# Stacks loaded head by head, each set of three copies in one transfer, and the rotary spread moved ahead of the later stacks

## The chip, the cores and the metric

The program runs on all eight cores of one Trainium2 chip, each core working for itself; there is no exchange between cores. The metric is the device time of one execution on the slowest core, in microseconds, as the median of several executions. A profile shows one execution on the core with the longest span.

## What is computed

The input is `resid`, four sequences of 1,024 tokens with 128 features. Four layers follow one another. Each normalises `x` over the features, puts the result through a mixer and, beside it, through a feed-forward part, and adds mixer(xn) * silu(ffn(xn)) to `x`. The mixers are a selective state-space scan, a linear attention, a softmax attention with 16 heads of 8 features over all keys (the plain attention here), and a causal softmax attention with 16 heads of 8 features whose queries and keys are rotated by position and put through a gelu (the rotary attention). The feed-forward parts are mixtures of experts with 16, 160, 16 and 8 experts. Only the last two layers are touched. Cut to their core:

```
dot  = einsum('bqhs,bkhs->bhqk', queries, keys)      # third layer, no mask
out  = softmax(dot) @ values ; out @ W_unify + b_unify

scores = einsum('bhqd,bhkd->bhqk', q, k) * scale     # fourth layer
scores = where(causal, -inf, scores)
out  = softmax(scores) @ v ; out @ wo + bo

y = sum over the chosen experts of weight * (silu(g) * u) @ down
```

## The kernel before, in words

Two cores share a sequence. Features lie on the 128 partitions, tokens along the rows. Until the last layer each core computes everything for its 1,024 tokens; in the last one it takes 512 queries of its own (every second block of 128) against all keys.

For attention, queries and keys in float32 are split by `Split` (L1774) into three bfloat16 parts, whose products together carry float32's accuracy. The scores of a head are one matmul whose contraction runs over nine blocks of 8 rows: each of three parts of the queries with each of three parts of the keys. Its operands are the **stacks** `kst` and `qst` (`Stacks`, L1819): 72 rows by 16 heads by tokens, and three further rows for the row maxima. In `qst` the 24 rows of the three query parts stand three times below one another; in `kst` each key part (8 rows) stands three times, then the next part. To get from features on partitions to this layout, `Split.sync_move` (L1804) stores the parts to scratch in DRAM with heads and features exchanged, and `load_keys` and `load_queries` read them back. They work by groups of four heads (GH = 4): a key copy is one transfer of 8 rows, a query copy one of 24 rows, a row being the four heads' tokens next to each other (8 KB; 4 KB for the rotary queries). Nine key and three query transfers make one group, each counted on the group's semaphore.

The layer has two stages. In the projection stage (`project_plain` L1886, `project_rotary` L1959) SP stores the parts and loads the first group; the others compute projections, split, and the router's choice of experts. A barrier of all engines ends it. In the attention stage (`attend`, L2178) the order of all work is written out ahead by `attention_order` (L2110), and every engine follows the same list. First come the matmuls that find each row's maximum ("find", L2311): PE writes a tile into a ring of three banks, DVE reduces it (L2407, L2402), POOL splits the maximum of a head into three parts (L2271 to L2276), PE turns them, DVE copies them (L2396), and POOL moves them into `qst` by a small transfer (L2284). The scores (L2326), the exponentials on ACT (L2367) and the sums (L2343) follow four heads behind. In between lie the experts: gate and up matmuls (L1702), the product with the router's weight on POOL (L1770), and the down matmul (L1717) two blocks later. In the plain stage POOL's first product stands in the list just ahead of the move of head 4's maxima; in the rotary stage the first two of 34 blocks are shared ones and need no weight, and the ninth block's gate matmul comes just after the first tile of head 5.

POOL's product needs `wide`, the router's weights spread over partitions. After the first two tiles PE and ACT write the weights as rows, SP stores them to a table in DRAM (`sync_store`, L1479) and reads the table back with each row repeated (`spread`, L1490: 16 transfers of 256 KB in the plain stage, 8 of 128 KB in the rotary one). SP's own list in the attention stage is: the two masks (rotary only), the second group of stacks, the store of the rows once they are written, the third and fourth group, the spread once the store has landed, and the expert weights that were not loaded before (rotary only: seven transfers, in blocks of four; the first two come in the projection stage). All these transfers go through SP's one queue.

Lines that the change and the prediction touch:

```
pe.wait_ge(stacks.loaded[h // GH], stacks.count)   # L2309, before the first tile of heads 1, 5, 9, 13
self.router.wait_wide(pool)                        # L1766, before POOL's first product
```

Of the kernel before, what the change touches and what calls it, by code (L numbers as in the profile page):

```python
# [17 lines left out]
BATCHES, L = 4, 1024  # L18
# [17 lines left out]
NH, HD = 16, 8  # L36
GH = 4
KT = L // P
NPART = 3
ROWS = NPART * NPART * HD  # L40
# [26 lines left out]
class Steps:  # L67


    def __init__(self, eng, sem, base=0):  # L70
        self.eng, self.sem, self.base, self.n = eng, sem, base, 0
# [26 lines left out]
def load(eng, sem, pairs):  # L98

    for dst, src in pairs:  # L100
        eng.dma_start(dst, src).then_inc(sem, 16)
# [712 lines left out]
class LinearWeights:  # L814
# [16 lines left out]
    def wait(self, eng):  # L831
        eng.wait_ge(self.loaded, 16 * len(self.loads))
# [941 lines left out]
class Split:  # L1774
# [29 lines left out]
    def sync_move(self, sp, stacks):  # L1804

        ready = (self.hi, self.mid, self.lo)
        for a in range(NPART):
            for j, n in enumerate(self.sizes):
                sp.wait_ge(ready[a][j], 1)
                dst = bass.AP(self.scratch[j].tensor, a * HD * NH * n, [[n, NH], [NH * n, HD], [1, n]])  # L1810
                sp.dma_start(dst, self.parts[j][:, a, :]).then_inc(self.stored[a][j], 16)
        for a in range(NPART):
            sp.wait_ge(self.stored[a][1], 16)
            stacks.load_keys(sp, 0, a)
            sp.wait_ge(self.stored[a][0], 16)
        stacks.load_queries(sp, 0)


class Stacks:  # L1819
# [4 lines left out]
    def __init__(self, io, sb, sem, scratch, queries):  # L1824
        self.io, self.scratch, self.queries = io, scratch, queries
        self.k = sb("kst", [ROWS + NPART, NH, L], BF16)
        self.q = sb("qst", [ROWS + NPART, NH, queries], BF16)
        self.loaded = [sem(f"stacks{hg}") for hg in range(NH // GH)]
        self.ones_in = sem("ones_in")
        self.count = (NPART + NPART * NPART) * 16  # L1830

    def load_queries(self, queue, hg):

        heads, queries, rows = slice(hg * GH, (hg + 1) * GH), self.queries, NPART * HD
        src = bass.AP(self.scratch[0].tensor, hg * GH * queries, [[NH * queries, rows], [1, GH * queries]])
        for b in range(NPART):
            queue.dma_start(self.q[b * rows:(b + 1) * rows, heads, :].rearrange("r h t -> r (h t)"), src
                            ).then_inc(self.loaded[hg], 16)

    def load_keys(self, queue, hg, part):  # L1840

        heads = slice(hg * GH, (hg + 1) * GH)
        src = bass.AP(self.scratch[1].tensor, (part * HD * NH + hg * GH) * L, [[NH * L, HD], [1, GH * L]])
        for b in range(NPART):
            rows = slice((part * NPART + b) * HD, (part * NPART + b + 1) * HD)
            queue.dma_start(self.k[rows, heads, :].rearrange("r h t -> r (h t)"), src).then_inc(self.loaded[hg], 16)

    def load(self, queue, hg):

        self.load_queries(queue, hg)  # L1850
        for part in range(NPART):
            self.load_keys(queue, hg, part)

    def sync_ones(self, sp):
        sp.dma_start(self.k[ROWS:ROWS + NPART, :, :], self.io["ones_rows"]).then_inc(self.ones_in, 16)
# [322 lines left out]
def attend(nc, io, tag, vst, stacks, num, den, causal, router, side, scale=1.0, queries=L, accs=None, lead=LEAD_PLAIN):  # L2178
# [4 lines left out]
    chunks, NG = queries // CH, NH // GH  # L2183
# [5 lines left out]
    tiles = []  # L2189
# [9 lines left out]
    with stage(nc, "a" + tag) as (sb, ps, sem):  # L2199
# [32 lines left out]
        def head_of(n):  # L2232

            it, hh = divmod(n, GH)
            return it // NG, it % NG * GH + hh

        with nc.Block() as block:
            @block.sync
            def _(sp):
                def store(it):  # L2240
                    qc, hg = divmod(it, NG)
                    sp.wait_ge(acc_read, it + 1)
                    for hh in range(GH):
                        row = (hg * GH + hh) * HD
                        for i, dst in enumerate((num, den)):
                            sp.dma_start(dst[row:row + HD, qc * CH:(qc + 1) * CH],
                                         accs[32 * hh + HD * i:32 * hh + HD * (i + 1), it % 2, :]
                                         ).then_inc(acc_out[it % 2], 16)

                if causal:  # L2250
                    load(sp, hide_in, [(hide[:, :], io["hide"])])
                    load(sp, mask_in, [(mask[:, :, :], io["mask"])])
                stacks.load(sp, 1)
                router.sync_store(sp)
                for hg in range(2, NG):
                    stacks.load(sp, hg)
                router.spread(sp)
                side.load(sp, EARLY_PARTS, len(side.w_in))
                for e in order:
                    if e[0] == "sum" and e[2] == KT - 1:  # L2260
                        store(e[1])
                for i in range(2):
                    sp.wait_ge(acc_out[i], STORES * (NPASS // 2))
# [30 lines left out]
            @block.tensor  # L2294
            def _(pe):
                def find(i):
                    what, n, tile = entry = finds[i]
                    ring.wait_free(pe, entry)
                    slot = ring.bank(entry)
                    if what == "turn":  # L2300
                        pe.wait_ge(mparts_ready, n + 1)
                        pe.transpose(slot.bitcast(BF16)[0:NPART * QC, 0:P],
                                     mparts[:, n % GH, :, :].rearrange("p a k -> p (a k)"), identb[:, :]
                                     ).then_inc(ring.filled, 1)
                        return
                    qt, half, k0, k1 = tile
                    qc, h = head_of(n)
                    if tile == tiles[0] and qc == 0 and h % GH == 0:
                        pe.wait_ge(stacks.loaded[h // GH], stacks.count)  # L2309
                    q0 = qc * CH + qt * P  # L2310
                    mm = pe.matmul(slot[:, 0:k1 - k0], qst[0:ROWS, h, q0:q0 + P], kst[0:ROWS, h, k0:k1],  # L2311
                                   start=True, stop=True)
                    mm.then_inc(ring.filled, 1)

                def scores(it, g, hh):
                    qc, h = head_of(it * GH + hh)
                    n = (it * KT + g) * GH + hh
                    if g == 0:
                        pe.wait_ge(mrow_in[hh], 16 * (it + 1))
                        if causal and it == 0:  # L2320
                            pe.wait_ge(mask_in, 16)
                    if n >= NSC:
                        pe.wait_ge(prob_ready, n - NSC + 1)
                    lo = lows[g]
                    slot = score[:, n % NSC, :]
                    mm = pe.matmul(slot[:, 0:CH - lo], kst[:, h, g * P:(g + 1) * P], qst[:, h, qc * CH + lo:(qc + 1) * CH],  # L2326
                                   start=True, stop=True)
                    if causal:
                        mm = pe.matmul(slot[:, 0:P], identb[:, :], mask[:, g % HALVES, :],
                                       start=False, stop=True, skip_group_check=True)  # L2330
                    mm.then_inc(score_mm, 1)

                def add_up(it, g):
                    h0 = it % NG * GH
                    pe.wait_ge(prob_ready, (it * KT + g + 1) * GH)
                    if g == 0 and it > 0:
                        pe.wait_ge(acc_read, it)
                    elif g == 0:

                        router.wait_rows(pe)  # L2340
                    lo = lows[g]
                    for hh in range(GH):
                        mm = pe.matmul(acc[32 * hh:32 * hh + 32, lo:CH], vst[:, g, h0 + hh, :], prob[:, g % 2, hh, lo:CH],  # L2343
                                       start=(g == 0), stop=(g == KT - 1), skip_group_check=True)
                    mm.then_inc(av_mm, 1)

                pe.wait_ge(stacks.ones_in, 16)
                for e in order:
                    if e[0] == "find":
                        find(e[1])  # L2350
                    elif e[0] == "score":
                        scores(*e[1:])
                    elif e[0] == "sum":
                        add_up(*e[1:])
                    elif e[0] == "gate":
                        side.tensor(pe, ring, e[1])
                    elif e[0] == "rows":
                        router.tensor_turn(pe, (side.acc, acc))
# [449 lines left out]
```

## Time and profile before

| what | us |
|---|---|
| median of two runs (1231.71 to 1248.54) | 1240.12 |
| the profiled execution's own time | 1235.0 |
| its span, on the slowest core | 1232.9 |
| shortest span of a core in it | 1195.2 |
| PE busy | 1069.8 (87%) |
| DVE busy | 708.0 (57%) |
| ACT busy | 511.0 (41%) |
| POOL busy | 269.5 (22%) |
| DMA, bytes moved on the core | 48.65 MB |

The span runs from the first to the last instruction of that core; the execution's own time is 2.1 us longer. The third layer runs from about 657 to 998 us of the span, the fourth from there to the end. The times in the rows below are microseconds from the span's start. "DMA share" is the mean busy share of the core's 16 DMA engines. SP's rows are the issues of transfers, not their duration.

### The profile page before, as it was taken

The numbers are of one execution on the slowest core, as the hardware profiler recorded it, in microseconds if no ns is written. First come the engines' busy times: TensorE is split into PE (matmuls) and PEld (weight loads), VectorE is DVE, ScalarE is ACT, GpSimd is POOL, SyncE is SP. The second block draws the span as 40 slices with busy tenths as digits, with TensorE's granted clock in tenths as the row PEclk, the third lists the DMA queues.
The fourth block names the chain that finished last, engine by engine and source line by source line (L and its number), as shares of the span: only waits on it lengthen the run. The fifth ranks groups of instructions, "written<-read, shape, count | busy, mean of one in ns | idle before, by whom it ended". The sixth has DMA issues, their size and how long they took to land. (4 is left out here: it accounts for less than half of the span.)

```text
span 1232.9 us, 12620 instructions; the slowest of 8 cores (1195.2 to 1232.9 us)
## 1 busy us (share of the span) xinstructions
PE 1069.8 (87%) x4002; PEld 426.2 (35%) x4002; DVE 708.0 (57%) x1215; ACT 511.0 (41%) x879; POOL 269.5 (22%) x409
## 2 busy tenths in 40 slices
PE   7797888799999999999996539999999676599995
PEld 4332222356333344434444102323332142244432
DVE  4668888777232333433334536888895274477633
ACT  4364555531424333343334015666667341044451
POOL 1335665350000000000000112233322010343421
PEclk8866888988888899999998557999999887899998
DMA  4301000030700000000004770000000147600000
GB/s 119 71 0 27 0 1 0 1 121 4 240 1 0 1 1 1 1 1 1 1 0 114 131 154 2 5 6 5 7 7 8 29 139 127 223 1 6 6 5 16
DMA packets 20986, 48.65 MB, mean 39 GB/s; under 512 B 8497, under 2 KB 11306, under 8 KB 18546
## 3 DMA queue, kind: packets, MB, share of 16 engines
q1 hardware_dynamic: 19384, 47.68, 15.4%
q8 instruction: 32, 0.52, 0.2%
q0 software_dynamic: 1536, 0.16, 0.1%
q14 instruction: 34, 0.28, 0.1%
HBM read 42.93 MB, written 3.16 MB: 37 GB/s over the span
## 5 line engine op out<-in xcount | busy, mean ns | idle before, releaser
L2367 ACT ACTIVATE a_prob<-a_score 128x512 f32<-128x512 f32 (+3 forms) x384 | 182.7, 547 | 119.8 <-PE a_score L2326 81.2
L1375 DVE TENSOR_TENSOR f_hid<-f_pw,f_sg 128x512 f32<-128x512 f32 x160 | 107.0, 689 | 208.9 <-PE f_pw L1223 107.1
L2407 DVE TENSOR_REDUCE a_mx<-a_ring 128x1 f32<-128x512 f32 x288 | 186.1, 683 | 59.3 <-PE a_ring L2311 57.5
L1316 ACT ACTIVATE f_sg<-f_pg 128x512 f32<-128x512 f32 x162 | 96.2, 597 | 201.4 <-PE f_pg L1263 201.4
L2311 PE MATMUL a_ring<-e_kst,e_qst 72*128 72x512 bf16 x352 | 138.8, 409 | 32.9 <-DMA e_qst<-scratch2q 19.2
L2326 PE MATMUL a_score<-e_qst,e_kst 75*128 75x512 bf16 (+3 forms) x384 | 132.8, 361 | 26.2 <-DMA e_qst<-a_mrow 21.1
L1232 PE MATMUL f_acc<-f_hid,f_late 128*128 128x512 f32 x216 | 115.6, 619 | 0.0
L1263 PE MATMUL f_pg<-xn,f_late 128*128 128x512 f32 x216 | 113.8, 609 | 1.9 <-ACT f_sg L1316 1.9
L1865 POOL MEMSET vst<- 128x2048 f32 x2 | 3.6, 1804 | 419.5 <-POOLq L64 419.5
L2343 PE MATMUL a_acc<-a_prob,vst 128*32 128x512 f32 (+3 forms) x768 | 93.8, 561 | 0.0
L1770 POOL TENSOR_TENSOR e_hid<-e_prod,wide 128x512 f32<-128x512 f32 x48 | 60.9, 1271 | 125.2 <-DVE e_prod L1749 90.1
L2311 PEld LDWEIGHTS a_ring<-e_kst,e_qst 72*128 72x128 bf16 x352 | 35.1, 101 | 142.2 <-DVE a_mx L2407 67.8
L742 POOL TENSOR_TENSOR ms_hc<-ms_hs,ms_c_sb 128x1024 f32<-128x1024 f32 x31 | 72.9, 2353 | 48.1 <-DVE ms_hs L765 48.1
L1740 DVE SCALAR_TENSOR_TENSOR e_sg<-e_th,a_ring 128x512 f32<-128x512 f32 x50 | 34.4, 687 | 83.4 <-ACT e_th L1726 83.4
L1726 ACT ACTIVATE e_th<-a_ring 128x512 f32<-128x512 f32 x50 | 29.9, 597 | 120.3 <-PE a_ring L1702 119.0
L659 PE MATMUL ms_p_y<-ms_hc,ident 128*128 128x512 f32 x124 | 72.7, 716 | 4.1 <-POOL ms_hc L742 2.5
L1702 PE MATMUL a_ring<-xn_own,e_w 128*128 128x512 f32 x136 | 68.8, 629 | 1.9 <-DVE a_mx L2402 1.2
L709 ACT ACTIVATE ms_decay<-delta,a_neg 128x512 f32<-128x512 f32 x64 | 43.9, 687 | 55.2 <-DVE ms_hs L765 55.1
L1263 PE MATMUL f_pg<-xn,e_early 128*128 128x512 f32 x108 | 61.2, 652 | 3.1 <-ACT f_sg L1316 3.1
L2326 PEld LDWEIGHTS a_score<-e_qst,e_kst 75*128 75x128 bf16 x384 | 37.2, 98 | 73.6 <-DMA e_qst<-a_mrow 22.3
L1232 PE MATMUL f_acc<-f_hid,e_early 128*128 128x512 f32 x108 | 62.0, 658 | 0.0
L1263 PEld LDWEIGHTS f_pg<-xn,f_late 128*128 128x128 f32 x216 | 42.1, 195 | 56.0 <-issue 47.6
(357 smaller groups left out, 1448.5 us busy)
## 6 DMA issues: line engine op xcount, KB each, us to landing
e_w<-in_e_w SPq DMA_DIRECT2D x10, 768.0 KB, 15.2
f_late<-in_e_w SPq DMA_DIRECT2D x6, 1152.0 KB, 16.1
wide<-table SPq DMA_DIRECT2D x24, 256.0 KB, 15.4
e_early<-in_e_w SPq DMA_DIRECT2D x3, 1152.0 KB, 12.7
e_kst<-scratch2k SPq DMA_DIRECT2D x36, 64.0 KB
e_qst<-scratch2q SPq DMA_DIRECT2D x12, 192.0 KB
e_kst<-scratch3k SPq DMA_DIRECT2D x36, 64.0 KB
wide<-table SPq DMA_DIRECT2D x16, 128.0 KB, 3.7
```

Of the source, the lines that this page charges most:

```text
L659: mm = pe.matmul(cut(p_y, c), ident[:, :], cut(hc[:, m % BUF, :], c), start=(m % NS == 0), stop=False, skip_group_check=True)
L742: pool.tensor_tensor(hc[:, m % BUF, :], hs[:, m % BUF, :], c_sb[:, m % 2, :], ALU.mult).then_inc(hc_ready, 1)
L1232: pe.matmul(acc[:, :], weight(r, 1), hid[:, k % BUF, :], start=(r == 0), stop=(r == NB - 1)).then_inc(down_mm, 1)
L1263: pe.matmul(pg[:, k % 2, :], weight(r, 0), cut(xn, c), start=True, stop=True).then_inc(gate_mm, 1)
L1316: act.activation(sg[:, k % BUF, :], pg[:, k % 2, :], ACT.Silu).then_inc(sg_ready, 1)
L1375: dve.tensor_tensor(hid[:, k % BUF, :], pw[:, r % QUAD, :], sg[:, k % BUF, :], ALU.mult).then_inc(hid_ready, 1)
L1702: pe.matmul(ring.bank(entry), self.w[:, r, i, :], self.xn[:, c * CH:(c + 1) * CH], start=True, stop=True).then_inc(ring.filled, 1)
L2311: mm = pe.matmul(slot[:, 0:k1 - k0], qst[0:ROWS, h, q0:q0 + P], kst[0:ROWS, h, k0:k1], start=True, stop=True)
L2326: mm = pe.matmul(slot[:, 0:CH - lo], kst[:, h, g * P:(g + 1) * P], qst[:, h, qc * CH + lo:(qc + 1) * CH], start=True, stop=True)
L2343: mm = pe.matmul(acc[32 * hh:32 * hh + 32, lo:CH], vst[:, g, h0 + hh, :], prob[:, g % 2, hh, lo:CH], start=(g == 0), stop=(g == KT - 1), s ...
L2367: act.activation(prob[:, g % 2, hh, lows[g]:CH], score[:, n % NSC, 0:CH - lows[g]], ACT.Exp, scale=scale).then_inc(prob_ready, 1)
L2407: dve.tensor_reduce(mx[:, hh, qt, half:half + 1], slot[:, 0:k1 - k0], AX.X, ALU.max).then_inc(ring.emptied, 1)
```

## The change

`load_keys` and `load_queries` take a first head and a count of heads in place of a group. A set of three copies becomes one transfer: its DRAM side begins with a step of zero and a count of three, its other side is 24 rows of `kst` or 72 of `qst`. So a load of any number of heads is four transfers in place of twelve. The projection stages load the stacks of the first head alone. The attention stages load heads two to four one by one, each with a semaphore of its own, and then the later groups as before. PE waits before the first tile of each of the heads 1 to 4 and of heads 5, 9 and 13. In the plain stage the order of SP's list stays: second group, store of the rows, third and fourth group, spread. In the rotary stage the store and the spread now come ahead of groups two to four.

```diff
@@ -1811,9 +1811,9 @@
                 sp.dma_start(dst, self.parts[j][:, a, :]).then_inc(self.stored[a][j], 16)
         for a in range(NPART):
             sp.wait_ge(self.stored[a][1], 16)
-            stacks.load_keys(sp, 0, a)
+            stacks.load_keys(sp, 0, 1, a)
             sp.wait_ge(self.stored[a][0], 16)
-        stacks.load_queries(sp, 0)
+        stacks.load_queries(sp, 0, 1)
 
 
 class Stacks:
@@ -1825,31 +1825,38 @@
         self.io, self.scratch, self.queries = io, scratch, queries
         self.k = sb("kst", [ROWS + NPART, NH, L], BF16)
         self.q = sb("qst", [ROWS + NPART, NH, queries], BF16)
-        self.loaded = [sem(f"stacks{hg}") for hg in range(NH // GH)]
+        self.loaded = [sem(f"stacks{h}") for h in range(GH)] + [sem(f"stacks{h}") for h in range(GH, NH, GH)]
         self.ones_in = sem("ones_in")
-        self.count = (NPART + NPART * NPART) * 16
-
-    def load_queries(self, queue, hg):
-
-        heads, queries, rows = slice(hg * GH, (hg + 1) * GH), self.queries, NPART * HD
-        src = bass.AP(self.scratch[0].tensor, hg * GH * queries, [[NH * queries, rows], [1, GH * queries]])
-        for b in range(NPART):
-            queue.dma_start(self.q[b * rows:(b + 1) * rows, heads, :].rearrange("r h t -> r (h t)"), src
-                            ).then_inc(self.loaded[hg], 16)
-
-    def load_keys(self, queue, hg, part):
-
-        heads = slice(hg * GH, (hg + 1) * GH)
-        src = bass.AP(self.scratch[1].tensor, (part * HD * NH + hg * GH) * L, [[NH * L, HD], [1, GH * L]])
-        for b in range(NPART):
-            rows = slice((part * NPART + b) * HD, (part * NPART + b + 1) * HD)
-            queue.dma_start(self.k[rows, heads, :].rearrange("r h t -> r (h t)"), src).then_inc(self.loaded[hg], 16)
-
-    def load(self, queue, hg):
-
-        self.load_queries(queue, hg)
+        self.count = (NPART + 1) * 16
+
+    def landed_in(self, h):
+
+        return self.loaded[h] if h < GH else self.loaded[GH - 1 + h // GH]
+
+    def load_queries(self, queue, h, heads):
+
+        queries, rows = self.queries, NPART * HD
+        src = bass.AP(self.scratch[0].tensor, h * queries, [[0, NPART], [NH * queries, rows], [1, heads * queries]])
+        queue.dma_start(self.q[0:ROWS, h:h + heads, :].rearrange("r h t -> r (h t)"), src
+                        ).then_inc(self.landed_in(h), 16)
+
+    def load_keys(self, queue, h, heads, part):
+
+        size = NPART * HD
+        src = bass.AP(self.scratch[1].tensor, (part * HD * NH + h) * L, [[0, NPART], [NH * L, HD], [1, heads * L]])
+        queue.dma_start(self.k[part * size:(part + 1) * size, h:h + heads, :].rearrange("r h t -> r (h t)"),
+                        src).then_inc(self.landed_in(h), 16)
+
+    def load(self, queue, h, heads):
+
+        self.load_queries(queue, h, heads)
         for part in range(NPART):
-            self.load_keys(queue, hg, part)
+            self.load_keys(queue, h, heads, part)
+
+    def wait(self, eng, h):
+
+        if h < GH or h % GH == 0:
+            eng.wait_ge(self.landed_in(h), self.count)
 
     def sync_ones(self, sp):
         sp.dma_start(self.k[ROWS:ROWS + NPART, :, :], self.io["ones_rows"]).then_inc(self.ones_in, 16)
@@ -2250,11 +2257,19 @@
                 if causal:
                     load(sp, hide_in, [(hide[:, :], io["hide"])])
                     load(sp, mask_in, [(mask[:, :, :], io["mask"])])
-                stacks.load(sp, 1)
-                router.sync_store(sp)
-                for hg in range(2, NG):
-                    stacks.load(sp, hg)
-                router.spread(sp)
+                for h in range(1, GH):
+                    stacks.load(sp, h, 1)
+                if causal:
+                    router.sync_store(sp)
+                    router.spread(sp)
+                    for h in range(GH, NH, GH):
+                        stacks.load(sp, h, GH)
+                else:
+                    stacks.load(sp, GH, GH)
+                    router.sync_store(sp)
+                    for h in range(2 * GH, NH, GH):
+                        stacks.load(sp, h, GH)
+                    router.spread(sp)
                 side.load(sp, EARLY_PARTS, len(side.w_in))
                 for e in order:
                     if e[0] == "sum" and e[2] == KT - 1:
@@ -2305,8 +2320,8 @@
                         return
                     qt, half, k0, k1 = tile
                     qc, h = head_of(n)
-                    if tile == tiles[0] and qc == 0 and h % GH == 0:
-                        pe.wait_ge(stacks.loaded[h // GH], stacks.count)
+                    if tile == tiles[0] and qc == 0:
+                        stacks.wait(pe, h)
                     q0 = qc * CH + qt * P
                     mm = pe.matmul(slot[:, 0:k1 - k0], qst[0:ROWS, h, q0:q0 + P], kst[0:ROWS, h, k0:k1],
                                    start=True, stop=True)
```

## Rows read from the trace of the kernel before

**Rows 1.** The page's first part: busy us, share of the span, instructions

```profile
PE 1069.8 (87%) x4002; PEld 426.2 (35%) x4002; DVE 708.0 (57%) x1215; ACT 511.0 (41%) x879; POOL 269.5 (22%) x409
```

**Rows 2.** Waits, whole span: engine line <- releaser, us in total, times, longest

```profile
POOL e_hid L1770 <- DMA wide<-table: 34.9, 2, 24.1
...
PE a_score L2326 <- DMA e_qst<-a_mrow: 21.1, 2, 17.9
...
PE a_ring L2311 <- DMA e_qst<-scratch2q: 19.2, 1, 19.2
...
PE a_e_acc L1717 <- POOL e_hid L1770: 11.7, 2, 11.3
```

**Rows 3.** Timeline, SP, plain stage: start, us, what was issued, count

```profile
673.41 0.53 SPq L1811 DMA_DIRECT2D scratch2k<-p_parts  x1
673.99 4.62 SPq L1846 DMA_DIRECT2D e_kst<-scratch2k  x9
678.65 3.54 SPq L1837 DMA_DIRECT2D e_qst<-scratch2q  x6
...
691.94 0.31 SPq L1486 DMA_DIRECT2D table<-wide  x1
...
703.40 14.34 SPq L1495 DMA_DIRECT2D wide<-table  x16
```

**Rows 4.** Timeline, DVE, the two plain stages' border

```profile
677.92 0.29 DVE L1629 TENSOR_TENSOR e_weight<-e_weight,e_recip 128x128 f32<-128x128 f32 x1
681.05 0.09 DVE L2431 MEMSET a_mx<- 128x32 f32 x1 [2.83 <-PEq L64]
```

**Rows 5.** Timeline, PE, plain attention

```profile
688.57 1.01 PE L2311 MATMUL a_ring<-e_kst,e_qst 72*128 72x512 bf16 x2 [19.16 <-DMA e_qst<-scratch2q]
...
740.39 0.61 PE L2326 MATMUL a_score<-e_qst,e_kst 75*128 75x512 bf16 x1 [17.93 <-DMA e_qst<-a_mrow]
```

**Rows 6.** Timeline, POOL, plain attention

```profile
737.40 1.26 POOL L1770 TENSOR_TENSOR e_hid<-e_prod,wide 128x512 f32<-128x512 f32 x1 [24.06 <-DMA wide<-table]
738.61 0.61 POOL L2284 DMA_DIRECT2D e_qst<-a_mrow  x1
```

**Rows 7.** Timeline, SP, rotary stages

```profile
1013.50 4.35 SPq L1846 DMA_DIRECT2D e_kst<-scratch3k  x9
...
1028.02 0.26 SPq L1486 DMA_DIRECT2D table<-wide  x1
...
1039.42 5.25 SPq L1495 DMA_DIRECT2D wide<-table  x8
```

**Rows 8.** Timeline, PE, rotary attention

```profile
1025.72 0.80 PE L2311 MATMUL a_ring<-e_kst,e_qst 72*128 72x256 bf16 x2 [10.44 <-DMA e_qst<-scratch3q]
...
1059.43 2.08 PE L1717 MATMUL a_e_acc<-e_hid,e_w 128*128 128x512 f32 x2 [11.27 <-POOL e_hid L1770]
...
1074.25 1.96 PE L1702 MATMUL a_ring<-xn_own,e_w 128*128 128x512 f32 x4 [0.37 <-DVE a_mx L2407]
```

**Rows 9.** Stretches, plain: length, busy of each engine, PEclk, DMA share, GB/s

```profile
677.00:680.00 3.00, 0.00 (x0) 0.00 (x0) 1.08 (x5) 0.00 (x0) 0.00 (x0) 0.50 0.53 104
680.00:682.00 2.00, 0.00 (x0) 0.00 (x0) 0.09 (x1) 0.00 (x0) 0.00 (x0) 0.50 0.92 115
676.00:704.00 28.00, 13.77 (x33) 3.73 (x33) 15.11 (x34) 1.17 (x2) 2.96 (x12) 0.50 0.68 125
...
724.00:728.00 4.00, 0.00 (x0) 0.00 (x0) 0.00 (x0) 0.00 (x0) 0.00 (x0) 0.50 1.02 223
729.00:736.00 7.00, 0.00 (x0) 0.00 (x0) 0.00 (x0) 0.00 (x0) 0.00 (x0) 0.50 0.52 156
```

**Rows 10.** Stretch, rotary, expert weights landing

```profile
1056.00:1062.00 6.00, 2.57 (x5) 0.84 (x5) 0.94 (x2) 0.00 (x0) 2.48 (x2) 0.50 1.02 415
```

**Rows 11.** Transfers of the page: issues, KB each, median us to landing

```profile
e_qst<-a_mrow POOLq DMA_DIRECT2D x48, 3.0 KB, 1.7
```

**Rows 12.** Costliest groups of the page: count, busy us, mean ns, idle before

```profile
L2407 DVE TENSOR_REDUCE a_mx<-a_ring 128x1 f32<-128x512 f32 x288 | 186.1, 683 | 59.3 <-PE a_ring L2311 57.5
```

## The prediction

> **What bounds the kernel now.** I read the page's busy times first: PE is busy 87% of the span and DVE about half [rows 1]. A matrix-bound kernel can still lose time where PE stands still, so the list of waits came next. Four of its rows touch what the change edits [rows 2]: PE waits 19.2 us for the first stacks of the plain attention, twice (21.1 us, the longest 17.9) for a row of maxima, and 11.3 us for POOL's product, because POOL waits twice (34.9 us, the longer time 24.1) for the spread table `wide`. Then the timelines around both attention stages, engine by engine, and last the stretch view, for what the DMA engines did in between.
>
> Plain stage. SP issues nine key loads and three query loads for heads 1 to 4 and only then reaches the barrier; loads of the next four heads follow at once [rows 3]. The router's last DVE step starts at 677.92, but the next stage starts on DVE at 681.05 [rows 4], because SP issues until about 680.0. PE starts at 688.57 [rows 5]. The spread (16 transfers) is issued from 703.40 [rows 3] and POOL gets `wide` at 737.40; the move of head 4's maxima is queued behind that product on POOL, and PE's scores of head 4 wait for the move until 740.39 [rows 5, 6]. So the plain stage resumes when the DMA stream of stacks and spread is done, whatever PE did before.
>
> Rotary stage. The same picture, smaller: PE waits 10.4 us for its first stacks, starts at 1025.72, and after other work stands still for 11.27 us until 1059.43 because the spread was issued from 1039.42, behind all stacks [rows 7, 8].
>
> What the stream runs at: while 8-row key copies are moving alone, the DMA engines are busy 0.53 on the mean, about 8 of 16, at 104 GB/s; when 24-row query copies join, 0.92. In the 128- or 64-row spread it is 1.02 at 223 GB/s. Then comes a tail, seven microseconds at 0.52 and 156 GB/s: half the engines are done, the other half still work off what the stacks left them [rows 9]. A copy of 64 KB in 8 rows is thus not cut finer than its 8 rows, although 8 KB rows could be cut: the share follows the count on the outermost level of the copy.
>
> **The change, part by part.** The new copies put a step of zero with count 3 outermost on the DRAM side, and the 8 or 24 rows inside it. By the reading above, such a copy is cut in three: three engines carry all stacks. The rows of before do not show a copy with a small outer count over many rows; the other reading (total rows count) is a rival below. The Trainium skill (DMA: Bandwidth & Descriptors, section Rules for kernel authors) states that a leading zero-step broadcast of c copies confines a DMA to at most c engines; no run here shows it yet. By that rule the sum is the one below; by total rows it would be the rival's.
>
> Rate of one engine, r, not shown for three alone. From above: 415 GB/s at share 1.02, in weights, is 25.4 GB/s for each of 16 [rows 10]. From below: the stacks over 28 us, 125 GB/s at 0.68, give 11.5. The nearest row is the tail, few engines reading the same DRAM rows again and again: 156 / (0.52 x 16) = 18.8 [rows 9]. With three instead of eight there is less to collide, so I take 22, midway from the tail to the ceiling.
>
> Plain stage, bytes on each of the three: a head is 144 rows of 2 KB, 98 kB; a group of four 393 kB.
> - First head: the third key part still waits for the last store (nine loads took 4.62 us where 4.12 is usual, so until about 677.2 [rows 3]). Its copy and the query copy issue at 0.45 us each, SP ends at 678.1, as the router does (677.92 + 0.29). The barrier took 1.0 us after SP, so the stage starts at 679.2 instead of 681.05. Landing: issue at 677.7, 1.7 us as for a small transfer [rows 11], and 66 kB / 22 = 3.0 us: 682.4. PE starts 6 us earlier.
> - Heads 2 to 4: twelve issues (5.3 us of SP instead of nothing for these heads there). Three times 98 kB: 13.4 us, done at 695.4. DVE's eight maxima of a head take 8 x 0.683 = 5.5 us [rows 12], so the heads are needed some 5.5, 11 and 16.5 us after PE's start, from 688 on, and have landed by 687, 691 and 696: the waits on PE cost nothing; all of PE's order is queued behind such a wait, up to 10 us at r = 11.5, and that is covered by the stall below.
> - Groups 2 to 4: 3 x 393 / 22 = 53.6 us, to 749. The store of the rows and the spread lie behind them on the same three engines; the spread's share, 262 kB on each engine at the tail's 18.8, is 13.9 us: `wide` at 763 instead of 737.4. PE resumes 3 us later, 766 instead of 740.4: **+26 us**. The 6 us won at the start are lost in this stall.
> - Ends: r = 25.4 gives 682 + 58 + 10 to 14 = 750 to 754, +13 to +17; r = 11.5 gives 826 to 835, +89 to +98.
>
> Rotary stage: a head is 74 kB on each of the three, a group 295 kB.
> - First head lands at about 1020.5 (SP's keys start at 1013.50 [rows 7], the same steps as above); PE and DVE start some 5 us earlier than 1025.72. The mask for the maxima is issued ahead of heads 2 to 4 and has little before it.
> - Heads 2 to 4: 221 / 22 = 10 us, to 1031.3. The table's store and SP's wait for it are now in front of groups 2 to 4: landed at 1033. The spread, 1 MB at 223 GB/s, 4.7 us, and 1.7 us: `wide` at 1040 instead of 1058. PE asked for its first weighted product at 1059.43 - 11.27 = 1048.2 and will at 1043, so the 11.3 us stall goes [rows 2]. PE is 16 us ahead.
> - Late next: the expert weights of blocks 9 to 12. They are issued behind the groups, and their own three engines' part waits for 3 x 295 / 22 = 40.2 us: 1040 + 40.2 + 2 + 0.5 = 1083. Before, that matmul ran at 1074.25 [rows 8] without waiting; PE, 16 us ahead, reaches it at 1058 and waits 25 us. Net **+9 us**. Group 2 itself lands at 1053.5, just ahead of its first use at 1057.
> - Ends: r = 25.4 gives 1076, +1.5; r = 11.5 gives 1130, +55.
>
> Edits at nothing: eight fewer issues for each set (some 0.45 us each on SP) outside the first stage lie beside the stream; if the stream were short they would count, 3.6 us a set at most. Three more semaphores in each stage, counts and arguments: nothing.
>
> Sum: 26 + 9 = **+35 us**. The profiled execution takes 1235.0 us, so 1270; it lies 5 us under the median of the two runs shown, between them. Ends of this mechanism: +15 and +153, 1250 and 1388.
>
> **Rivals.** (a) The copies are cut by their 24 or 72 rows: faster. Heavy engines now carry 491 kB of plain stacks; spread evenly over 16 it is 295, at 11.5 GB/s 17 us less, at 24 rows on 8 to 12 engines some 6. The rotary stage keeps its 16 us, or 11 if its groups at 115 GB/s hold the weights up until 1063. Together -17 to -33: about 1210. For it: the 24-row copies of before do keep more engines busy than the 8-row ones. Against: nothing in those rows has rows and outer count apart. It decides where the share during stacks is above 0.7. (b) The stream ends when it did: what balance gives, 2 KB rows and waits take, PE's earlier starts vanish in the two stalls: 1230 to 1240. For it: both stages are paced by the stream. Against: the rotary stall of 11.3 us is removed by order alone, unless the weights take it back. (c) Three engines at the full 25.4, which the tail speaks against: 1250, no measurable change.
>
> **Numbers.** Three engines, in the lower half of r or at the value I took: slower by over 2%, 0.58. Three engines near full rate, 0.17, together with (b), 0.08, and a weak form of (a), 0.05: within 2%, 0.30 (two percent, 25 us, is about what a measurement of this kernel tells from no change). (a) in full: faster, 0.12. Forecast 1270, its own range 1250 to 1345. To hold 8 in 10 the range must reach down to (b) and the weak (a), 1226, and leaves out (a) in full and r below about 13.5: 1226 to 1345.
>
> **What would show it.** In the profile after: the DMA share while stacks move falls to about 0.2 (3 of 16) with some 65 GB/s; one group takes about 18 us in the plain stage. PE's first maxima start at about 682 and 1021. POOL's wait for `wide` in the plain stage grows, its end near 763; in the rotary stage it is gone or short, and PE waits instead for the expert weights near 1058 to 1083. A share of 0.7 or more during stacks, and `wide` before 737, would make it wrong. If the share is 0.2 and the wait ends at 750, r was too low.

## The result and the profile after

The changed kernel takes 1277.4 us in the median (nine runs, 1275.86 to 1322.2), the kernel before 1241.17 us beside it; the ratio is 1.0361, 95% interval 1.034 to 1.0383: slower. The forecast was 1270 us, slower. The profiled execution took 1277.99 us, its slowest core a span of 1275.9 us (before: 1235.0 and 1232.9). By the ratio the change costs about 44.5 us. Ratios compare only undisturbed runs, in which no die ran at a lower clock than the other, and are thus not the quotients of the medians given, which are over all runs; beside the first four experiments the kernel before has one such run (1229.82 us), so their ratios have no interval.

Each attention layer starts with the issue of the ones rows, which the change does not touch. I use it as the zero of the two layers, because the cores do not reach it at the same time. In the kernel before, SP's timeline:

```profile
657.07 0.26 SPq L1855 DMA_DIRECT2D e_kst<-in_ones_rows  x1
...
998.15 0.26 SPq L1855 DMA_DIRECT2D e_kst<-in_ones_rows  x1
```

After, SP's timeline (start, us, what was issued, count), answering to [rows 3] and [rows 7]:

```profile
660.27 0.26 SPq L1862 DMA_DIRECT2D e_kst<-in_ones_rows  x1
...
693.69 0.42 SPq L1486 DMA_DIRECT2D table<-wide  x1
...
694.91 10.04 SPq L1847 DMA_DIRECT2D e_kst<-scratch2k  x3
...
707.17 10.95 SPq L1847 DMA_DIRECT2D e_kst<-scratch2k  x3
718.16 32.96 SPq L1495 DMA_DIRECT2D wide<-table  x16
...
1027.71 0.26 SPq L1862 DMA_DIRECT2D e_kst<-in_ones_rows  x1
...
1062.00 3.90 SPq L1495 DMA_DIRECT2D wide<-table  x8
```

Three issues take 10 us and sixteen take 33 us: SP itself is held up while it hands transfers over. After, stretches around both stages (length, busy of PE, PEld, DVE, ACT and POOL, granted clock, DMA share, GB/s), answering to [rows 9, 10]:

```profile
684.00:720.00 36.00, 24.76 (x55) 6.68 (x55) 24.54 (x46) 3.63 (x5) 5.94 (x23) 0.55 0.20 75
720.00:744.00 24.00, 1.14 (x5) 0.31 (x4) 2.65 (x6) 1.21 (x3) 0.00 (x0) 0.57 0.57 153
744.00:754.00 10.00, 0.00 (x0) 0.00 (x0) 0.00 (x0) 0.00 (x0) 0.00 (x0) 0.50 0.59 158
756.00:764.00 8.00, 0.00 (x0) 0.00 (x0) 0.00 (x0) 0.00 (x0) 0.00 (x0) 0.50 0.19 77
1072.00:1086.00 14.00, 12.49 (x33) 4.61 (x32) 9.67 (x24) 2.37 (x4) 7.83 (x11) 1.00 0.20 81
1088.00:1106.00 18.00, 0.00 (x0) 0.00 (x0) 0.00 (x0) 0.00 (x0) 1.98 (x5) 0.52 1.00 259
```

While stacks move, the share is 0.20 at 75 to 81 GB/s: three engines of 16, whatever number of transfers is queued. From 756 on, everything else is done and the three still work. After, POOL's and then PE's timeline (idle before, and what ended it):

```profile
764.99 1.26 POOL L1770 TENSOR_TENSOR e_hid<-e_prod,wide 128x512 f32<-128x512 f32 x1 [55.83 <-DMA wide<-table]
...
1072.36 2.49 POOL L1770 TENSOR_TENSOR e_hid<-e_prod,wide 128x512 f32<-128x512 f32 x2 [0.46 <-DMA wide<-table]
```

```profile
684.38 1.01 PE L2326 MATMUL a_ring<-e_kst,e_qst 72*128 72x512 bf16 x2 [13.31 <-DMA e_qst<-scratch2q]
...
713.74 0.59 PE L2326 MATMUL a_ring<-e_kst,e_qst 72*128 72x512 bf16 x1 [7.49 <-DMA e_kst<-scratch2k]
...
767.93 0.61 PE L2341 MATMUL a_score<-e_qst,e_kst 75*128 75x512 bf16 x1 [46.79 <-DMA e_qst<-a_mrow]
...
1082.56 1.98 PE L1702 MATMUL a_ring<-xn_own,e_w 128*128 128x512 f32 x4 [0.36 <-DVE a_mx L2417]
1114.53 3.78 PE L1702 MATMUL a_ring<-xn_own,e_w 128*128 128x512 f32 x4 [28.14 <-DMA e_w<-in_e_w]
```

PE starts its first maxima 24.1 us after the ones rows instead of 31.5 us, and then stands still 46.8 us, not 17.9 us, before head 4's scores [rows 5]. In the rotary layer the 11.3 us stall [rows 8] is gone and a new one of 28.1 us has come, at the ninth block's gate matmul. Set side by side:

| stretch on the slowest core | before | after | more |
|---|---|---|---|
| start to the ones rows of the plain layer | 657.1 | 660.3 | 3.2 |
| from there to PE resuming head 4's scores | 83.3 | 107.7 | 24.3 |
| from there to the rotary layer's ones rows | 257.8 | 259.8 | 2.0 |
| from there to the ninth block's gate matmul | 76.1 | 86.8 | 10.7 |
| from there to the end | 158.6 | 161.3 | 2.7 |
| span | 1232.9 | 1275.9 | 43.0 |

So 35 of the 43 us lie in the two stretches with the stalls that the change touches. The first line is code that did not change (cores before reached it between 636.5 and 658.3 us), and the third line's 2.0 us is within what cores of one run differ by (254.6 to 259.9 us before). The two stretches differ from core to core as well, but before and after stay apart: over the eight cores the second line is 76.5 to 83.3 us before and 106.4 to 109.1 after, the fourth 64.9 to 76.6 and 86.3 to 91.0.

### The profile page after: what moved, and what is told of

It reads as the page before. It is cut to its first block and busy times, and to the rows that moved or that the text cites. A ratio compares the mean times of both kernels' runs of the same rounds, so it can differ in the third digit from the quotient of the medians.

```text
span 1275.9 us, 12586 instructions; the slowest of 8 cores (1267.6 to 1275.9 us)
## 1 busy us (share of the span) xinstructions
PE 1067.1 (84%) x4002; PEld 425.1 (33%) x4002; DVE 707.8 (55%) x1215; ACT 511.1 (40%) x879; POOL 269.5 (21%) x409
## 5 line engine op out<-in xcount | busy, mean ns | idle before, releaser
L2341 PE MATMUL a_score<-e_qst,e_kst 75*128 75x512 bf16 (+3 forms) x384 | 132.6, 361 | 51.9 <-DMA e_qst<-a_mrow 46.8
L1702 PE MATMUL a_ring<-xn_own,e_w 128*128 128x512 f32 x136 | 70.4, 642 | 29.7 <-DMA e_w<-in_e_w 28.1
L2326 PEld LDWEIGHTS a_ring<-e_kst,e_qst 72*128 72x128 bf16 x352 | 34.9, 100 | 138.2 <-DVE a_mx L2422 67.5
## 6 DMA issues: line engine op xcount, KB each, us to landing
e_early<-in_e_w SPq DMA_DIRECT2D x3, 1152.0 KB, 11.1
```

Of the source, the lines that this page charges most:

```text
L1702: pe.matmul(ring.bank(entry), self.w[:, r, i, :], self.xn[:, c * CH:(c + 1) * CH], start=True, stop=True).then_inc(ring.filled, 1)
```

## The experiments

Theory A: the leading count of three puts every merged transfer on the same three engines, and the stalls follow from that. The rivals: the merging itself, or loading the first head alone, costs the time, whatever engines are used. The table has the times and, for the slowest core of each profile, the two stretches of the table above that the change touches: P, from the plain layer's ones rows to PE resuming, and R, from the rotary layer's to the ninth block's gate matmul. The runs from `queries_apart` on ran on another chip, on which the kernel before is faster, so only ratios compare across the sets; the last two are a third set. No profile of the kernel before was taken on that chip, so P and R there compare safely only among these runs.

| run | median us | before beside it | ratio | P | R |
|---|---|---|---|---|---|
| before | 1241.17 | - | 1 | 83.3 | 76.1 |
| after | 1277.4 | 1241.17 | 1.036 (1.034 to 1.038) | 107.7 | 86.8 |
| `merged` | 1276.21 | 1229.82 | 1.037 | 104.1 | 90.4 |
| `rows_outer` | 1225.88 | 1229.82 | 0.995 | 76.2 | 65.7 |
| `apart` | 1247.56 | 1229.82 | 1.013 | 94.4 | 78.4 |
| `spread_first` | 1222.71 | 1229.82 | 0.995 | 80.2 | 66.9 |
| `queries_apart` | 1241.54 | 1210.91 | 1.024 (1.018 to 1.030) | 95.8 | 83.9 |
| `outer_groups` | 1198.54 | 1210.91 | 0.988 (0.982 to 0.994) | 73.7 | 68.9 |
| `outer_early` | 1195.25 | 1210.91 | 0.986 (0.979 to 0.994) | 70.7 | 68.1 |
| `apart_set` | 1216.76 | 1234.53 | 1.001 (0.994 to 1.009) | 91.7 | 60.2 |
| `outer_groups_early` | 1200.04 | 1234.53 | 0.983 (0.972 to 0.994) | 68.4 | 62.3 |

**`merged`: the kernel before with the merging alone.** Groups of four, the order of before, and for the keys (the queries likewise)

```diff
-        src = bass.AP(self.scratch[1].tensor, (part * HD * NH + hg * GH) * L, [[NH * L, HD], [1, GH * L]])
-        for b in range(NPART):
-            ...
+        src = bass.AP(self.scratch[1].tensor, (part * HD * NH + hg * GH) * L, [[0, NPART], [NH * L, HD], [1, GH * L]])
+        queue.dma_start(self.k[part * size:(part + 1) * size, heads, :]..., src)
```

> The kernel before with one thing done: each set of three copies in one transfer, groups of four heads and all orders as before. Theory A: share about 0.19 while stacks move, the first group on three engines takes 393 kB / 25.5 GB/s = 15 us, so the first tile of the plain stage is some 6 us later than before, the plain table some 25 us later, the rotary table some 12 us later; 1275 to 1295 us. Rival B: no measurable change from before, about 1240 us.

It took 1276.21 us, at the low end of A's range and the whole loss; over the cores P is 103.7 to 106.0 us and R 89.5 to 90.7. SP's timeline and PE's in the plain stage:

```profile
697.11 0.35 SPq L1486 DMA_DIRECT2D table<-wide  x1
714.34 31.17 SPq L1495 DMA_DIRECT2D wide<-table  x16
```

```profile
693.74 1.01 PE L2309 MATMUL a_ring<-e_kst,e_qst 72*128 72x512 bf16 x2 [23.75 <-DMA e_qst<-scratch2q]
763.25 0.61 PE L2324 MATMUL a_score<-e_qst,e_kst 75*128 75x512 bf16 x1 [39.17 <-DMA e_qst<-a_mrow]
```

The same held-up issue (31 us for 16) and the same late resumption as after, with neither the first head alone nor the new order. The merging suffices. That leaves open whether the number of transfers or their shape does it.

**`rows_outer`: the changed kernel with its four transfers a set, the 24 rows outermost.**

```diff
-  [[0, NPART], [NH * queries, rows], [1, heads * queries]]                          # queries
+  [[NH * queries, rows], [0, NPART], [1, heads * queries]]
-  (part * HD * NH + h) * L, [[0, NPART], [NH * L, HD], [1, heads * L]]              # keys
+  h * L, [[NH * L, size], [1, heads * L]]       # key scratch rows interleaved by part
```

> The changed kernel with the rows of the stacks in another order, so that the same four transfers for a load begin with a count of 24 on both sides: queries with the step of zero inside the 24 rows, keys as three transfers that each read all 24 rows (their scratch rows interleaved). Same bytes, same number of transfers, same heads, same order. Theory A: 12 engines, share about 0.75, plain table 5 to 10 us earlier than before, 1208 to 1225 us. Rival C (one transfer that reads the same rows three times is slow as such): as the changed kernel, about 1277 us.

The key scratch is written interleaved for this, and the first load waits for all stores. It took 1225.88 us, 1 us above A's range and some 52 us below the changed kernel, with the same number of transfers of the same bytes, although a query transfer still has its zero step, only further in (a key transfer has none now). Its stretches (columns as above) and SP's issue of the spread:

```profile
685.00:695.00 10.00, 8.54 (x16) 1.54 (x15) 9.84 (x20) 0.00 (x0) 2.70 (x11) 0.50 0.62 145
695.00:716.00 21.00, 15.32 (x30) 3.80 (x30) 15.05 (x29) 3.67 (x5) 3.23 (x13) 0.58 0.98 183
```

```profile
697.46 11.81 SPq L1495 DMA_DIRECT2D wide<-table  x16
```

The share while stacks move alone is 0.62 at 145 GB/s instead of 0.20 at 75; A had expected about 0.75. The outermost count decides, not the merging, and, as far as the queries tell, not the zero step. Against the kernel before, 0.995 by a single run is no clear gain.

**`apart`: the changed kernel with every copy its own transfer again**, twelve a set, first head alone and order kept (the two loops over `b` of the kernel before, with `h` and `heads`).

> The changed kernel with one thing undone: every copy is a transfer of its own again (8 rows of keys, 24 of queries); first head alone, heads one by one and the rotary order stay. Theory A (a copy set with a count of three outermost runs on three of the 16 engines): the share of the DMA engines while stacks move is back above 0.5, the first tile stays about 25 us after the start of the plain projection, POOL has the plain table at about the time of before, the rotary stall of 11 us is gone; 1220 to 1232 us. Rival B (the loss comes from the 2 KB rows, the single heads or the order): still slower than before, 1260 us or more.

1247.56 us, between the two ranges: a miss for both theories. SP's timeline, and PE's:

```profile
658.88 0.26 SPq L1864 DMA_DIRECT2D e_kst<-in_ones_rows  x1
...
704.90 0.40 SPq L1486 DMA_DIRECT2D table<-wide  x1
...
716.46 11.36 SPq L1495 DMA_DIRECT2D wide<-table  x16
```

```profile
753.26 0.61 PE L2343 MATMUL a_score<-e_qst,e_kst 75*128 75x512 bf16 x1 [32.61 <-DMA e_qst<-a_mrow]
...
1065.80 2.08 PE L1717 MATMUL a_e_acc<-e_hid,e_w 128*128 128x512 f32 x2 [6.11 <-POOL e_hid L1770]
```

The stretch in which heads two to four are loaded (columns as above):

```profile
684.00:700.00 16.00, 13.57 (x34) 3.61 (x32) 14.07 (x26) 1.17 (x2) 3.36 (x12) 0.50 0.22 53
```

The share is 0.22, not above 0.5 as A expected, but here SP's issuing fits as the limit: a head's twelve issues take 5.55 us, at 0.46 us each, for 295 kB, and that is the 53 GB/s of the row. These three sets stand in front of the store, which is issued 46.0 us after the ones rows, where before it was 34.9 us [rows 3], and the spread 57.6 instead of 46.3. P is 11.1 us longer than before. In the rotary stage 6.11 us of the old 11.27 us stall [rows 8] are left. The expectation had costed these issues at nothing.

**`apart_set`** tests that: `apart` with heads two to four as one set of twelve.

```diff
-                for h in range(1, GH):
-                    stacks.load(sp, h, 1)
+                stacks.load(sp, 1, GH - 1)
```

> The changed kernel with every copy its own transfer again, as in the run `apart`, and heads two to four loaded as one set of 12 transfers in place of three sets (36 transfers). Theory A (`apart` was slower than forecast because SP issued 36 transfers of 0.46 us each ahead of the router's store and spread): 24 issues fewer are 11 us, the store goes out that much earlier and the scores go on some 8 to 12 us earlier; with the rotary stage's gain left as it is the ratio to the kernel before is 0.985 to 1.000. Rival B (heads loaded in small rows, or the first head alone, cost the transfers themselves): the ratio stays at 1.007 to 1.015, as in `apart`.

The ratio is 1.001 (0.994 to 1.009), a hair above A's range and under B's by its middle; the interval reaches into both. SP's timeline and PE's:

```profile
668.47 0.31 SPq L1486 DMA_DIRECT2D table<-wide  x1
...
682.99 19.70 SPq L1495 DMA_DIRECT2D wide<-table  x16
```

```profile
728.54 0.61 PE L2342 MATMUL a_score<-e_qst,e_kst 75*128 75x512 bf16 x1 [29.87 <-DMA e_qst<-a_mrow]
...
1030.71 1.13 PE L1717 MATMUL a_e_acc<-e_hid,e_w 128*128 128x512 f32 x2 [0.37 <-POOL e_hid L1770]
```

The store does go out 31.7 us after the ones rows (at 636.82), 14.4 us earlier than in `apart`, and the spread 46.2 us after, 11.4 us earlier, as A says. But in the plain stage PE gains only 2.7 us on the slowest core: SP goes on 14.5 us after the store, where the 24 issues in between take some 9 us and the rest is waiting for the store to land, and the spread's issue is held up to 19.7 us. What holds the transfers up there, with stacks in small copies queued ahead, stays open; P is 78.9 to 92.0 us over the cores of this run and 84.0 to 99.9 in `apart`. The gain that A had not reckoned with is in the rotary stage: the spread is issued 30.1 us after the ones rows (at 986.08) instead of 42.6, the stall before POOL's product falls from 6.11 to 0.37 us, and R is 60.1 to 62.4 us over the cores, in `apart` 65.4 to 78.5. So the issue time is one part of `apart`'s miss, above all in the rotary stage. How large a part is not told apart from the chip, on which an issue takes 0.33 us (3.00 us for nine) and not 0.46.

**`spread_first`: the kernel before with the rotary store and spread ahead of groups two to four**, and nothing else.

```diff
-                stacks.load(sp, 1)
-                router.sync_store(sp)
-                for hg in range(2, NG):
-                    stacks.load(sp, hg)
-                router.spread(sp)
+                router.sync_store(sp)      # rotary only
+                router.spread(sp)
+                for hg in range(1, NG):
+                    stacks.load(sp, hg)
```

> The kernel before with one thing done: in the rotary attention the table's store and the spread are issued ahead of stack groups two to four. Both theories: the stall of 11 us before POOL's first product goes; the expert weights now wait for three groups at some 115 GB/s, 23 us after 1038, and land about when the ninth block asks for them; 1225 to 1235 us. If the order itself were the loss: 1250 us or more.

1222.71 us, 7 us under the single 1229.82 us of the kernel before and 2 us better than the range. PE's timeline in the rotary stage:

```profile
1041.04 1.12 PE L1717 MATMUL a_e_acc<-e_hid,e_w 128*128 128x512 f32 x2 [0.37 <-POOL e_hid L1770]
...
1059.98 3.48 PE L1702 MATMUL a_ring<-xn_own,e_w 128*128 128x512 f32 x4 [6.24 <-DMA e_w<-in_e_w]
```

The stall of 11.27 us [rows 8] is down to 0.37 us, and R is 9.2 us shorter (over the cores 60.6 to 66.9 instead of 64.9 to 76.6). Next in line, as the prediction had it, are the ninth block's weights: PE waits 6.24 us for them even with the copies as before. The reordering was the good part of the change; the merging buried it.

**`queries_apart`: half the dose.** The changed kernel with the query copies as three transfers of 24 rows, the keys still merged.

```diff
-        src = bass.AP(..., h * queries, [[0, NPART], [NH * queries, rows], [1, heads * queries]])
-        queue.dma_start(self.q[0:ROWS, ...], src)
+        src = bass.AP(..., h * queries, [[NH * queries, rows], [1, heads * queries]])
+        for b in range(NPART):
+            queue.dma_start(self.q[b * rows:(b + 1) * rows, ...], src)
```

> The changed kernel, but only the keys stay merged (three transfers of count 3 by 8 rows); each of the three query copies of a head or group is its own transfer of 24 rows again. Theory A (what counts is how much the three engines that a merged transfer runs on must carry): a group of four carries 1152 KB, 384 KB on each of three engines; with the queries apart it is 192 KB of keys on each of the three and the 576 KB of queries spread out. Over the 3.75 units behind the first head that takes about 22 us out of the projection stage's copies and, with the half-size queries there, about 9 us out of the rotary stage's: 1238 to 1255 us, between the kernel before and the changed one. Rival B (one transfer on three engines in each unit is enough, since PE waits for the last one of a unit): as the changed kernel, 1268 to 1282 us.

1241.54 us was inside A's range in microseconds, but both ranges were reckoned on the slower chip. The ratio is the fair measure: 1.024 of the 1229.82 us there is 1259 us, above A's 1238 to 1255 and below B's 1268 to 1282. Neither range holds, though the interval, 1252 to 1267 us, reaches into A's. SP's timeline and the list of waits:

```profile
692.84 27.41 SPq L1495 DMA_DIRECT2D wide<-table  x16
...
1047.56 20.56 SPq L1692 DMA_DIRECT2D e_w<-in_e_w  x7
```

```profile
PE a_score L2342 <- DMA e_qst<-a_mrow: 36.1, 1, 36.1
...
PE a_ring L1702 <- DMA e_w<-in_e_w: 23.6, 1, 23.6
```

With half of the stacks on three engines, P is 11.9 us below that of the changed kernel (I had expected 22) and R 2.9 us (I had expected 9), as far as profiles of two chips compare. The loss grows with what the three engines carry, but it is not the bytes divided by a constant rate; the rates in the last section fit this, and why they fall is not shown.

**Toward a better version.** `outer_groups` is the kernel before with the merged copies of `rows_outer`, groups of four and order kept; `outer_early` is `rows_outer` with the plain spread, too, issued ahead of groups three and four; `outer_groups_early` puts both spreads early in `outer_groups`.

```diff
                     router.sync_store(sp)
+                    router.spread(sp)
                     for h in range(2 * GH, NH, GH):
                         stacks.load(sp, h, GH)
-                    router.spread(sp)
```

> The kernel before, groups of four and its order kept, with the copies merged, but the 24 rows outermost in every transfer (queries: 24 rows, copy, elements; keys: the 24 rows of one piece of all parts, which needs the key scratch rows interleaved by part). Theory A (fewer issues ahead of the spread are worth their time once the transfers run on all engines): the issue of 12 transfers a group falls to 4; the store and the spread are issued some 8 us earlier, and the expert block's wide weights land that much earlier in both stages: 1215 to 1232 us. Rival B (the gain of the version with 24 rows outermost came from the first head alone and the rotary order): 1235 to 1245 us, as the kernel before.

> The version of the changed kernel with 24 rows outermost, and in the projection stage too the spread is issued ahead of the third and fourth group. Theory A (the end of the spread sets when attention goes on): its 16 issues start some 5 us earlier and share the engines with no group, so the scores go on 5 to 14 us earlier: 1210 to 1221 us. Rival B (the third or fourth group then comes too late for PE, or the second group, not the spread, is what the scores wait for): 1222 to 1235 us.

> The kernel before with its groups of four, the copies merged with the 24 rows outermost, and the spread issued ahead of groups three and four in the projection stage and ahead of groups two to four in the rotary stage. Theory A (the landing of the wide weights sets both stages, whatever the first head does): the spread starts some 5 us earlier than in `outer_groups` in the projection stage and shares the engines with fewer groups, 4 to 8 us there and 0 to 4 us in the rotary stage: ratio 0.978 to 0.985, level with or better than `outer_early`. Rival B (group two of the rotary stage then comes too late, or the e_w loads behind it do): ratio 0.986 to 1.000.

The ratios are 0.988, 0.986 and 0.983: all faster than both kernels, each interval below 1, none of them by a clear 2%, and not told apart from one another. In microseconds `outer_groups` and `outer_early` came out under their ranges because this chip is faster. Held against 1229.82, where the ranges were made, they are 1215 and 1213, as A says in both, in `outer_groups` at the very end of its range. For `outer_groups_early` 0.983 lies in A's range, but its interval (0.972 to 0.994) reaches into B's. SP's issue of the spread and PE's resumption in `outer_groups_early`:

```profile
669.06 9.87 SPq L1495 DMA_DIRECT2D wide<-table  x16
```

```profile
701.33 0.61 PE L2327 MATMUL a_score<-e_qst,e_kst 75*128 75x512 bf16 x1 [8.67 <-DMA e_qst<-a_mrow]
```

PE resumes 68.4 us after the ones rows (at 632.97) and waits 8.7 us instead of 17.9 [rows 5]. P is 73.7 with the rows outermost and 68.4 with the early spread, on the same chip (over the cores 70.8 to 74.6 and 64.6 to 68.4); loading the first head alone adds nothing to that that shows (`outer_early`, 69.0 to 72.0).

## Why the prediction was right, and where it missed

- **Three engines: right.** Forecast was a share of about 0.2; the rows show 0.19 and 0.20. The Trainium skill (DMA: Bandwidth & Descriptors, section Rules for kernel authors) says that a leading zero-step broadcast of c copies keeps a DMA on at most c engines; this trace agrees, with 0.19 to 0.20 of 16 engines for c = 3, and `rows_outer`, with 24 in that place, has 0.62. Rival (a) needed 0.7 or more and is out; rival (b) needed the stream to end when it did and is out.
- **The rate r: the step that failed.** I took 22 GB/s for each engine for all the stacks, and 18.8 for the spread behind them. Alone the three run at the ceiling that the prediction had: 75 GB/s over 36 us at 0.20, 25 GB/s each [rows 10: 25.4]. By its own words ("the wait ends at 750, r was too low") the wait should then have ended near 750. It ended at 764.99, or 761.8 counted from the ones rows as before, next to the 763 forecast. The other half of the error sits in the stretch that stacks and spread share. Each of the three engines carries 1573 kB of stacks and 262 kB of spread. Of that they moved some 900 kB from 684 to 720, some 230 from 756 to 765, and one head, 98 kB, before. That leaves about 600 kB for the 36 us between, 17 GB/s each: an estimate, and somewhat high since the second head had begun before 684. The mean over all busy engines in 744:754 agrees, 158 / (0.59 x 16) = 16.7. Two mis-sized terms, one up and one down, gave nearly the right sum; that the end came out at the 763 forecast is luck. Rival (c), three engines at full rate and no change, fell to this: the three held the full rate only while they were alone.
- **Plain stage:** forecast +26, measured +24.3. The first head's gain, forecast 6 us, was 7.4. Heads two to four cost PE no wait, as forecast. Group two did, 7.49 us at 713.74, covered by the longer stall behind it.
- **SP: missed.** I let SP's issues run on at 0.45 us each beside the stream. They were held up for 10 us in each of the last two groups, so the spread was issued 57.9 us after the ones rows instead of 46.3. `apart` shows the other side of the same step: issues ahead of the spread are not free.
- **Rotary stage:** forecast +9, measured +10.7. The stall for `wide` went (0.46 us of wait at 1072.36, and `spread_first` shows it alone). PE, ahead by then, came to the ninth block's gate matmul early and waited 28.1 us; forecast 25.
- **After the stall: not in the sum.** The last stretch is 2.7 us longer. The gate matmul after the 28 us of standing still takes 3.78 us where the one before the stall took 1.98; the granted clock is 1.00 (2.4 GHz) in 1072:1086 and 0.52, near 0.50 (1.2 GHz), in 1088:1106.
- **The rest of the 43 us** is the 3.2 and 2.0 us of unchanged code, which the forecast could not hold.

## What to carry to other kernels

Before merging copies into one transfer, look at the count on its outermost level: with 3 there, 16 engines became three and four issues in place of twelve cost some 46 us (`merged`, a ratio of 1.037 to 1229.82); with 24 there, the same four issues saved time (`outer_groups`, 0.988). Where an engine's queue ends in a transfer that everybody waits for (here the spread), count every issue and every byte ahead of it, and move it forward first: that change alone took 9 us off the rotary stretch of the slowest core, and some 7 us off the kernel. And when a stall is removed, price what the faster engine reaches next with the transfers that stand behind it: here that was a wait of 28 us in the changed kernel and of 6 us with the copies as before.

## What the runs showed that was not expected

- In these copies the rate of one engine was lower the more worked beside it: about 25 GB/s with three on stacks (0.20, 75), 15 in `rows_outer` (0.62, 145), 12 with stacks and spread together there (0.98, 183), and 12 in the 8-row copies before [rows 9: 0.53, 104]. In the weights all 16 reach 25 [rows 10], so the number alone does not do it. Five times the engines brought 2.4 times the bytes; what limits stacks and spread is not told by these runs.
- SP is held up when it hands transfers to busy engines: 10.95 us for three issues and 32.96 us for sixteen after, 9.87 us for the same sixteen in `outer_groups_early`.
